# Decoder layer with chunked linear attention: x of later batches turned by VectorE, and chunk states multiplied as block-diagonal squares

## Chip, cores and metric

The kernel runs on one core of one Trainium2 chip. The metric is the device time of one execution in microseconds (us), less is better. The runs of a kernel are compared by their median.

## What is computed

x is 4 batches of 512 tokens and 512 features, all fp32. Three sublayers follow, each with a residual and a layer norm: linear attention with decay (16 heads of 32 features, in chunks of 128 tokens), cross attention over a context, and a gated feed-forward. The change lies in the first. Its core, cut:

```
q, k, v = silu(x @ Wq), silu(x @ Wk), silu(x @ Wv)        # [b, n, 16, 32]
def step(S, (qb, kb, vb)):                                # one chunk of 128 tokens
    scores  = einsum('bchd,bshd->bhcs', qb, kb) * D
    o_intra = einsum('bhcs,bshd->bchd', scores, vb)
    o_inter = einsum('bchd,bhde->bche', qb, S) * q_decay
    S_new   = chunk_decay * S + einsum('bshd,bshe->bhde', kb * k_decay, vb)
o = rms_norm_per_head(o * sigmoid((x @ Wg1) @ Wg2)) * norm_w
x = layernorm(x + o @ Wo)
```

## The kernel before

All engines walk the same written-out list of stages (`heads`, `outputs_and_values`, `first_batch_start`, `last_batch`), and each issues what is its part of a stage; semaphores join them. The list is the order of each queue, also of SyncE's, which issues the loads. Batch 0 starts in `first_batch_start`; then a loop runs three times, with the heads of batch b and the projections of batch b+1 (`nb`); the last batch is written out, and is interleaved with the first work of the cross attention and the feed-forward (stages named "X"), which fill the rest of the program.

A batch has four groups g of four heads (J = 4, 4 x 32 = 128 partitions) and C = 4 chunks of 128 tokens. For a group, TensorE computes:
- `scores`: k times q, 16 products (L1563), which VectorE multiplies with the decay into `probs` (L1726);
- the projection q of the next group (L1527, 12 matmuls: each fp32 value is split into a high and a low part, `xt_hi` and `xt_lo`, and three of the four cross products are computed), `state` (L1583: k decayed times v), and the projection k of the next group;
- `values` (L1477 to L1494): for each chunk c, 4 products of v and `probs`, one a head, on 32 columns of the array each (L1487), and for c >= 1 also 4 products of `state` and the decayed queries `qd`, one a head, on a 32x32 corner each (L1492); all add up in bank 4. After c = 1 the gate (L1590) comes between;
- `k_turned`: three transposes of k (L1573), which ScalarE decays into `kn` (L1453).

VectorE sums up the chunk states into `state` (L1736, L1739: [128, 3, 32]), then `gated` multiplies bank 4 with the gate into `og` (L1752) and turns it in 32x32 blocks into `ogt` (L1756). ScalarE squares (`osq`, L1444), VectorE sums (`ss_raw`, `ss_e`; L1761, L1763), GpSimd raises to the power of -1/2 (`rs`, L1365) and scales `ogt` (L1367), VectorE turns it back (`turned_back`, L1768), ScalarE takes the high part (`ot_hi`, L1465) and VectorE the low part (`ot_lo`, L1772). The output projection (L1625, `out`) reads these.

x of the next batch is turned in group 2: tile t (128 tokens) is loaded into `xy`, TensorE turns it with four transposes (L1508) into bank t % 2, ScalarE copies it to `xt_hi` (L1422) and VectorE takes the difference to `xt_lo` (L1712), its source in PSUM. Four such stages `x` stand between the values of group 2. q of the next batch waits for all of them (L1517). y (x once more, for the residual) is loaded into the same `xy` afterwards.

Between all this, `prep` rounds the feed-forward's weights to fp8 values, nine pieces a batch: VectorE makes `magic` (L1703, L1706), GpSimd adds and subtracts it (L1342, L1348). GpSimd also makes `qd` (L1359).

## Time and profile before

| | us |
|---|---|
| median of 3 runs | 618.97 |
| runs | 618.71, 618.97, 1261.74 |
| profiled execution, own time | 618.54 |
| its span | 616.6 |
| iteration of the loop over batches | 68.12 |
| heads of the last batch, from | 235.7 |

The profile's times count from the start of the span. The span is the stretch in which the engines work; 1.9 us of the execution lie around it. The loop's three iterations run from about 31 to 235 us. "Idle before" is the time that an engine stood still ahead of an instruction, with the one that released it behind the arrow. Matmuls are pipelined: the chain of waits counts from start to start, which is what one costs in a row.

### The profile page before, as it was taken

What the parts mean: (1) busy time and instruction counts of PE and PEld (TensorE: products, weight loads), DVE (VectorE), ACT (ScalarE), POOL (GpSimd) and SP (SyncE); (2) the same over time, 40 slices, a digit from 0 to 9 for tenths busy, and PEclk for the clock granted to TensorE, in tenths of its full rate; (3) what the DMA queues carried; (4) which work ended last, traced back from release to release, by engine and by line L of the source; (5) the groups of instructions that cost most, each with busy time, mean ns of one, the idle gap of its engine ahead of it and who ended that gap; (6) DMA issues with size and microseconds to landing.
All of it is one profiled execution on the core that took longest, in us unless ns stands there. A gap on an engine that the chain in (4) does not pass through costs nothing.

```text
span 616.6 us, 11857 instructions
## 1 busy us (share of the span) xinstructions
PE 599.8 (97%) x4353; PEld 361.6 (59%) x4353; DVE 435.5 (71%) x779; ACT 223.2 (36%) x442; POOL 339.2 (55%) x345
## 2 busy tenths in 40 slices
PE   5999999999999999999999999999999999999996
PEld 4776687677876787667555444454444544444443
DVE  4858867787777866888976976878567686564434
ACT  6443430343124331448736611257202563023310
POOL 4169685869659675766655574442424433246333
PEclk9999999999999999999999999999999999999999
DMA  7703212241213312622352846328453150510001
GB/s 206 204 19 105 86 53 103 65 139 34 79 57 102 102 34 103 165 94 53 104 86 44 154 80 147 142 42 156 75 103 135 33 120 15 105 55 31 0 1 69
DMA packets 128753, 53.94 MB, mean 87 GB/s; under 512 B 97360, under 2 KB 112720, under 8 KB 128720
## 3 DMA queue, kind: packets, MB, share of 16 engines
q1 hardware_dynamic: 127520, 52.99, 33.5%
q10 hardware_dynamic: 1200, 0.53, 0.3%
q8 instruction: 18, 0.29, 0.2%
q14 instruction: 15, 0.12, 0.1%
HBM read 38.82 MB, written 14.68 MB: 87 GB/s over the span
## 4 chain that ended last, share of the span: by engine, by line
PE 86%; DVE 6%; ACT 4%; POOL 1%; issue 1%; DMA 1%; DVEq 0%; POOLq 0%; ACTq 0%
PE bank L945 23%; PE bank L1527 14%; PE bank L959 13%; PE bank L858 8%; PE bank L1538 7%; PE bank L1625 6%; PE bank L1487 3%; PE bank L1563 3%; PE bank L1492 2%; PE bank L1508 2%; PE bank L1547 1%; PE bank L1573 1%; PE bank L1590 1%; PE bank L1583 1%; DVE fu L1149 1%
## 5 line engine op out<-in xcount | busy, mean ns | idle before, releaser
L945 PE MATMUL bank<-x2t_hi,wgu 128*128 128x512 f16 x384 | 145.7, 379 | 0.9 <-DVE fu L1149 0.9
L945 PE MATMUL bank<-x2t_lo,wgu 128*128 128x512 f16 x384 | 145.5, 379 | 0.0
L716 POOL TENSOR_TENSOR fu_lo<-fu,fu_hi 128x512 f16<-128x512 f32 x48 | 57.2, 1192 | 102.4 <-ACT fu_hi L821 102.3
L959 PE MATMUL bank<-wdn,fu_hi 128*128 128x512 bf16 (+2 forms) x204 | 73.6, 367 | 0.7 <-POOL wdn L720 0.7
L959 PE MATMUL bank<-wdn,fu_lo 128*128 128x512 bf16 (+2 forms) x204 | 73.5, 366 | 0.0
L1365 POOL TENSOR_TENSOR rs<-ss_e,neg_half 128x16 f32<-128x16 f32 x16 | 48.5, 3033 | 40.5 <-DVE ss_e L1763 40.5
L945 PEld LDWEIGHTS bank<-x2t_hi,wgu 128*128 128x128 f16 x384 | 37.5, 98 | 48.9 <-DVE fu L1149 2.7
L827 ACT ACTIVATE th<-bank,tanh_scale 128x512 f32<-128x512 f32 x48 | 32.8, 683 | 86.2 <-PE bank L945 86.2
L945 PEld LDWEIGHTS bank<-x2t_lo,wgu 128*128 128x128 f16 x384 | 37.6, 98 | 43.6
L1342 POOL TENSOR_TENSOR raw<-raw,magic 128x512 f32<-128x512 f32 x36 | 50.6, 1406 | 15.2 <-DVE magic L1706 15.2
L1144 DVE SCALAR_TENSOR_TENSOR tu<-th,bank 128x512 f32<-128x512 f32 x48 | 32.7, 682 | 19.6 <-ACT th L827 19.5
L1726 DVE TENSOR_TENSOR probs<-bank,decay 128x512 f32<-128x512 f32 x64 | 39.6, 682 | 4.0 <-PE bank L1563 4.0
L1149 DVE SCALAR_TENSOR_TENSOR fu<-bank,fuse_scale,tu 128x512 f32<-128x512 f32 x48 | 36.1, 751 | 9.1 <-PE bank L945 8.0
L687 POOL TENSOR_TENSOR ve<-mv,eps_tile 128x1 f32<-128x1 f32 x32 | 9.5, 298 | 48.7 <-DVE mv L1168 35.6
L959 PEld LDWEIGHTS bank<-wdn,fu_hi 128*128 128x128 f16 x204 | 19.9, 98 | 23.2 <-issue 1.2
L1348 POOL TENSOR_TENSOR wgu<-raw,magic 128x512 f32 (+1 forms) x24 | 31.2, 1300 | 3.8 <-POOL raw L1342 3.3
L821 ACT ACTIVATE fu_hi<-fu 128x512 f16<-128x512 f32 x48 | 29.9, 623 | 9.3 <-DVE fu L1149 9.3
L959 PEld LDWEIGHTS bank<-wdn,fu_lo 128*128 128x128 f16 x204 | 19.9, 98 | 22.1
L1772 DVE TENSOR_TENSOR ot_lo<-og,ot_hi 128x512 fp32r<-128x512 f32 x16 | 21.2, 1324 | 11.8 <-ACT ot_hi L1465 11.8
L1527 PE MATMUL bank<-xt_hi,wq_hi 128*128 128x512 f32 x64 | 26.4, 413 | 1.0 <-DVE xt_lo L1712 1.0
L728 POOL TENSOR_TENSOR y<-y,x2k 128x512 f32<-128x512 f32 x15 | 19.0, 1269 | 15.1 <-DVE y L1193 15.1
L1438 ACT ACTIVATE qf<-bank 128x512 f32<-128x512 f32 x16 | 9.6, 599 | 47.8 <-PE bank L1527 47.6
(223 smaller groups left out, 1388.8 us busy)
## 6 DMA issues: line engine op xcount, KB each, us to landing
xy<-in_x_dram SPq DMA_DIRECT2D x32, 256.0 KB, 4.3
x_scratch<-xy SPq DMA_DIRECT2D x16, 256.0 KB, 3.2
x1n<-x_scratch SPq DMA_DIRECT2D x16, 256.0 KB, 4.0
out_dram<-y SPq DMA_DIRECT2D x15, 256.0 KB, 2.0
raw<-in_L_ffn_gate_w_dram SPq DMA_DIRECT2D x12, 256.0 KB, 2.7
raw<-in_L_ffn_up_w_dram SPq DMA_DIRECT2D x12, 256.0 KB, 2.9
raw<-in_L_ffn_down_w_dram SPq DMA_DIRECT2D x12, 256.0 KB, 2.6
x1b<-x_scratch SPq DMA_DIRECT2D x48, 64.0 KB, 2.3
```

Of the source, the lines that this page charges most:

```text
L716: nc.gpsimd.tensor_tensor(fu_lo[:, f, :], fu[:, f % 2, :], fu_hi[:, f, :], ALU.subtract).then_inc(flo_done, 1)
L827: nc.scalar.activation(th[:, f % 2, :], bank[f % 2][:], ACT.Tanh, scale=tanh_scale[:, f:f + 1]).then_inc(th_done, 1)
L858: mm = nc.tensor.matmul(out_, a(k), bb(k), start=(k == 0 and q == 0), stop=(k == len(ks) - 1 and q == 2))
L945: mm = nc.tensor.matmul(bank[first_bank + f % 2][:], wgu[:, w, k, f * P:(f + 1) * P], xt[:, k, :], start=(k + q == 0), stop=(k == K - 1 an ...
L959: mm = nc.tensor.matmul(bank[4 + t % 2 + h][:, cols], fa[:, f, t * P:(t + 1) * P], wdn[:, f, cols], start=(f + q == 0), stop=(f == FT - 1 ...
L1149: nc.vector.scalar_tensor_tensor(out=fu[:, f % 2, :], in0=bank[2 + f % 2][:], scalar=fuse_scale[:, f:f + 1], in1=tu[:, f % 2, :], op0=ALU. ...
L1342: nc.gpsimd.tensor_tensor(piece, piece, magic[:, r % 2, :], ALU.add).then_inc(raw_added, 1)
L1365: nc.gpsimd.tensor_tensor(rs[:, g, :], ss_e[:, g, :], neg_half[:], ALU.pow).then_inc(rs_ready, 1)
L1527: mm = nc.tensor.matmul(bank[n % 2][:], wt["w" + name][:, k, g * P:(g + 1) * P], xt[:, k, :], start=(k + i == 0), stop=(k == K - 1 and i = ...
L1538: mm = nc.tensor.matmul(bank[n % 2][:], xt[:, k, t * P:(t + 1) * P], wt["wv"][:, k, :], start=(k + i == 0), stop=(k == K - 1 and i == 2))
L1625: mm = nc.tensor.matmul(bank[6 + c % 2][:], ot[:, k, c * P:(c + 1) * P], wt["wo"][:, k, :], start=(k + i == 0), stop=(k == K - 1 and i == 2))
L1726: nc.vector.tensor_tensor(probs[:, :, j, :], bank[SC_BANK[j]][:].rearrange("p (c s) -> p c s", c=C), decay[:, g, j, :].unsqueeze(1).to_bro ...
```

## The change

1. In the loop, x of the next batch is no longer loaded as four tiles of 128 tokens and turned by TensorE. SyncE loads it in blocks (`load_x_blocks`: 16 transfers of 32 partitions a batch, half of them at the scores of group 0 and half at those of group 1), so that a turn of 32x32 blocks by VectorE completes it (`x_turn`, four of 128x512 a batch, in place). ScalarE's `xt_hi` and VectorE's `xt_lo` then work on a k block of 128 features and all 512 tokens, with SBUF as source. q of the next batch waits for each k block by itself. Batch 0 stays as it was.
2. The three chunk states of a group are set into three 128x128 squares `state_sq`, with the four heads' 32x32 states on the diagonal and zeros elsewhere (written once by GpSimd). VectorE copies the first two heads' states, ScalarE the other two (`square`). A new stage `inter` multiplies each square with `qd` in one fp32 product for all heads, after the values of all four chunks.
3. The order: the sum of squares of group 2 and weight piece 4 move behind the probs, state and copies of group 3 (on VectorE, and the power on GpSimd likewise); the first v projection of the next batch moves ahead of `gated` of group 3, and `k_turned` too in all groups, which on ScalarE puts `kn` and v ahead of the squares `osq`.

```
@@ heads
                     st += [("q_decay",) + later, ("state", b, g)]
+                    if g == 3:
+                        st += [("norm_factors", b, 2), ("prep", b, 4)]
...
                     st.append(("k",) + later)
+                    x_step = g == G - 2 and nb is not None
+                    if not x_step:
+                        st.append(("square", b, g))
+                    if g == 2 and nb is not None:
+                        st.append(("x_turn", nb, 2))
                     if g >= 1:
                         st.append(("turned_back", b, g - 1))
+                    if g in (1, 2) and nb is not None:
+                        st.append(("x_turn", nb, 0 if g == 1 else 3))
                     for c in range(C):
                         if g == G - 2 and nb is not None:
                             st.append(("x", nb, c))
                         st.append(("values", b, g, c))
                         if c == 1:
+                            if x_step:
+                                st.append(("square", b, g))
                             st.append(("gate", b, g))
-                        if c == 1 and g >= 1:
+                        if g >= 1 and c == (1 if g != 2 or nb is None else C - 1):
                             st.append(("ot", b, g - 1))
-                    st += [("gated", b, g), ("k_turned",) + later, ("norm_factors", b, g), ("prep", b, (1, 3, 4, 6)[g])]
+                    st += [("inter", b, g), ("k_turned",) + later]
+                    if g == G - 1:
+                        st.append(("v", nb, 0))
+                    st.append(("gated", b, g))
+                    if g == 1 and nb is not None:
+                        st.append(("x_turn", nb, 1))
+                    if g != 2 or nb is None:
+                        st += [("norm_factors", b, g), ("prep", b, (1, 3, 4, 6)[g])]
@@ SyncE
+                def load_x_blocks(b, k):
+                    sp.wait_ge(x1_stored[k], 16 * b)
+                    for q in range(J):
+                        sp.dma_start(xyb[q * HD:(q + 1) * HD, k, :].rearrange("s (r e) -> s r e", e=HD),
+                                     x_blocks[b, k, q]).then_inc(x_blocks_loaded[k], 16)
...
+                    elif name == "scores" and a[0] < 2 and not isinstance(b, int):
+                        for k in (2 * a[0], 2 * a[0] + 1):
+                            load_x_blocks(b + 1, k)
@@ ScalarE
+                        if not isinstance(b, int):
+                            act.wait_ge(pa_ps, pa_result(b - 1, PA_USES - 1))
+                            act.wait_ge(x_turned, K * (b - 1) + t + 1)
+                            nc.scalar.activation(xt_hi[:, t, :], xyb[:, t, :], ACT.Copy).then_inc(xth_done, 1)
+                            return
...
+                    elif name == "square":
...
+                        act.wait_ge(b5_done, b5_read(b, b5_use("state", g)))
+                        act.wait_ge(og_done, 1 + b * G + g)
+                        for j in (2, 3):
+                            r = slice(j * HD, (j + 1) * HD)
+                            mm = nc.scalar.activation(state_sq[r, :, r], state[r, :, :], ACT.Copy)
+                        mm.then_inc(square_done, 1)
@@ TensorE
-                    if c >= 1:
-                        for j in range(J):
-                            r = slice(j * HD, (j + 1) * HD)
-                            mm = nc.tensor.matmul(bank[4][r, span], state[r, c - 1, :], qd[r, g % 2, c - 1, :],
-                                                  start=False, stop=True, skip_group_check=True)
...
+                def inter(b, g):
+                    pe.wait_ge(qd_ready, b * G + g + 1)
+                    pe.wait_ge(square_done, 1 + b * G + g + 1)
+                    pe.wait_ge(square_half, b * G + g + 1)
+                    for c in range(1, C):
+                        nc.tensor.matmul(bank[4][:, c * P:(c + 1) * P], state_sq[:, c - 1, :], qd[:, g % 2, c - 1, :],
+                                         start=False, stop=True, skip_group_check=True).then_inc(pv_done, 1)
...
+                            if name == "q" and g == 0 and not first_batch:
+                                pe.wait_ge(xt_done, xt_read(b, k))
@@ VectorE
+                    elif name == "x_turn":
+                        k = a[0]
+                        dve.wait_ge(x_blocks_loaded[k], 16 * J * b)
+                        nc.vector.transpose(xyb[:, k, :], xyb[:, k, :]).then_inc(x_turned, 1)
...
+                        if not isinstance(b, int):
+                            nc.vector.tensor_tensor(xt_lo[:, t, :], xyb[:, t, :], f32v(xt_hi[:, t, :]), ALU.subtract
+                                                    ).then_inc(xt_done, 1)
+                            return
...
+                        dve.wait_ge(b5_done, b5_read(b, b5_use("state", g)))
+                        for j in (0, 1):
+                            r = slice(j * HD, (j + 1) * HD)
+                            copied = nc.vector.tensor_copy(state_sq[r, :, r], state[r, :, :])
+                        copied.then_inc(square_half, 1)
```

Group 2 in VectorE's queue, from the turn back of group 1 to the probs of group 3, before (`xt_lo` of the next batch in pairs around `ot_lo`):

```order
L1768 STREAM_TRANSPOSE og<-ogt 128x512
...
L1712 TENSOR_TENSOR xt_lo<-bank,xt_hi 128x4x128
...
L1772 TENSOR_TENSOR ot_lo<-og,ot_hi 128x512
...
L1752 SCALAR_TENSOR_TENSOR og<-gt,bank 128x512
...
L1756 STREAM_TRANSPOSE ogt<-og 128x512
L1761 TENSOR_REDUCE ss_raw<-osq 128x16
L1763 TENSOR_SCALAR ss_e<-ss_raw 128x16
...
L1726 TENSOR_TENSOR probs<-bank,decay 128x4x128 x4
```

and after the change (line numbers of the changed kernel; the transposes of `xy` are `x_turn`):

```order
L1801 COPY state_sq<-state 32x3x32 x2
L1755 STREAM_TRANSPOSE xy<-xy 128x512
L1828 STREAM_TRANSPOSE og<-ogt 128x512
...
L1760 TENSOR_TENSOR xt_lo<-xy,xt_hi 128x512
...
L1832 TENSOR_TENSOR ot_lo<-og,ot_hi 128x512
...
L1812 SCALAR_TENSOR_TENSOR og<-gt,bank 128x512
...
L1816 STREAM_TRANSPOSE ogt<-og 128x512
L1778 TENSOR_TENSOR probs<-bank,decay 128x4x128 x4
...
L1801 COPY state_sq<-state 32x3x32 x2
L1821 TENSOR_REDUCE ss_raw<-osq 128x16
L1823 TENSOR_SCALAR ss_e<-ss_raw 128x16
```

The two copies and two turns of x come in ahead of `xt_lo`, which now stands four times in a row ahead of `ot_lo`, and the sum of squares of group 2 has moved from ahead of the probs of group 3 to behind them and that group's copies.

The end of a group in TensorE's queue, from the gate to the next scores, before:

```order
L1590 MATMUL bank<-g_st,wg_st 128x512
L1487 MATMUL bank<-probs,v 32x128 x4
L1492 MATMUL bank<-qd,state 32x128 x4
...
L1573 MATMUL bank<-ident,kf 128x128 x3
L1563 MATMUL bank<-qf,kf 128x128 x16
```

and after:

```order
L1634 MATMUL bank<-g_st,wg_st 128x512
L1528 MATMUL bank<-probs,v 32x128 x8
...
L1538 MATMUL bank<-qd,state_sq 128x128 x3
...
L1617 MATMUL bank<-ident,kf 128x128 x3
L1605 MATMUL bank<-qf,kf 128x128 x16
```

The pairs of value and state products (of c = 2 and c = 3) have become eight value products in a row, and three products of the full width behind them.

## Rows read from the trace of the kernel before

**Rows 1.** The page, part 1: busy time, share of the span, instructions.

```profile
PE 599.8 (97%) x4353; PEld 361.6 (59%) x4353; DVE 435.5 (71%) x779; ACT 223.2 (36%) x442; POOL 339.2 (55%) x345
```

**Rows 2.** Windows, an iteration and the last batch: us, busy by engine, PEclk, DMA.

```profile
99.00:167.00 68.00, 67.94 (x682) 50.06 (x681) 51.42 (x91) 20.74 (x45) 48.61 (x38) 1.00 0.25 81
235.00:285.00 50.00, 48.18 (x596) 33.49 (x596) 40.22 (x79) 21.18 (x45) 29.93 (x26) 1.00 0.42 121
```

**Rows 3.** The chain of waits through an iteration: start, us, what.

```profile
102.17 1.10 PE bank L1563 x32
...
106.55 0.57 PE bank L1487 x16
...
107.47 0.43 PE bank L1590
...
109.32 0.48 PE bank L1573 x3
...
127.78 0.44 PE bank L1508 x4
128.22 0.36 PE bank L1487 x8
...
131.54 0.59 PE bank L1508 x4
...
140.63 0.65 PE bank L1487 x16
...
156.69 10.88 PE bank L1625 x48
167.57 2.72 PE bank L1527 x12
```

**Rows 4.** Timeline of VectorE in that iteration: start, us, line, in brackets idle before.

```profile
113.15 2.48 DVE L1726 TENSOR_TENSOR probs<-bank,decay 128x512 f32<-128x512 f32 x4
...
116.99 1.38 DVE L1706 TENSOR_SCALAR magic<-magic 128x512 f32<-128x512 f32 x1
...
119.71 1.36 DVE L1772 TENSOR_TENSOR ot_lo<-og,ot_hi 128x512 fp32r<-128x512 f32 x1 [0.72 <-ACT ot_hi L1465]
...
125.05 2.48 DVE L1726 TENSOR_TENSOR probs<-bank,decay 128x512 f32<-128x512 f32 x4
...
127.66 0.53 DVE L1739 SCALAR_TENSOR_TENSOR state<-state,qdec,bank 128x32 f32<-128x32 f32 x2
...
137.65 2.48 DVE L1726 TENSOR_TENSOR probs<-bank,decay 128x512 f32<-128x512 f32 x4
...
142.79 0.70 DVE L1768 STREAM_TRANSPOSE og<-ogt 128x512 f32<-128x512 f32 x1
...
145.79 0.69 DVE L1752 SCALAR_TENSOR_TENSOR og<-gt,bank 128x512 f32<-128x512 f32 x1 [0.22 <-DVE ot_lo L1772]
...
154.71 0.70 DVE L1768 STREAM_TRANSPOSE og<-ogt 128x512 f32<-128x512 f32 x1
156.10 1.68 DVE L1772 TENSOR_TENSOR ot_lo<-og,ot_hi 128x512 fp32r<-128x512 f32 x1 [0.70 <-ACT ot_hi L1465]
```

**Rows 5.** Two lines by source: duration in ns min/median/max, first and last start.

```profile
L1668 DVE TENSOR_TENSOR wv_lo<-probs,wv_hi x4: 691/692/694, 15.2 to 18.4; 128x512 fp32r<-128x512 f32 x4
...
L1736 DVE COPY state<-bank x16: 181/181/183, 37.6 to 274.5; 128x32 f32<-128x32 f32 x16
```

**Rows 6.** Timeline of GpSimd in that iteration.

```profile
116.63 1.45 POOL L1342 TENSOR_TENSOR raw<-raw,magic 128x512 f32<-128x512 f32 x1
...
119.51 1.01 POOL L1359 TENSOR_TENSOR qd<-qf,qdec 128x384 f32<-128x384 f32 x1
...
148.90 3.05 POOL L1365 TENSOR_TENSOR rs<-ss_e,neg_half 128x16 f32<-128x16 f32 x1 [0.70 <-DVE ss_e L1763]
152.02 1.05 POOL L1367 TENSOR_TENSOR ogt<-ogt,rs 128x512 f32<-128x512 f32 x1
```

**Rows 7.** Timeline of SyncE's queue in a later stretch.

```profile
308.21 9.30 SPq L614 DMA_DIRECT2D x1b<-x_scratch  x16
```

More of the change, by code:

```diff
@@ L65 @@
 PA_USES = C + C + 2 * G
+PA_LATER = C + 2 * G
 B5_USES = 1 + 3 * G
@@ L195, in build @@
             wv_hi_done, wv_lo_done = sem("wv_hi_done"), sem("wv_lo_done")
+            x_blocks_loaded = [sem(f"x_blocks{k}_loaded") for k in range(K)]
+            x_turned = sem("x_turned")
             x_loaded = [sem(f"x{t}_loaded") for t in range(C)]
@@ L317, in last_batch @@
                     ("X", "loads")] + st[loads:ctx] + [("X", "ctx")] + st[ctx:] + [
-                    ("scores", b, g), ("probs", b, g), ("norm_factors", b, g - 1), ("X", "qk_hi"), ("state", b, g), ("X", "qk_lo"),
-                    ("prep", b, 4), ("values", b, g, 0), ("values", b, g, 1), ("gate", b, g), ("X", "en", 0, 1),
+                    ("scores", b, g), ("probs", b, g), ("X", "qk_hi"), ("state", b, g), ("norm_factors", b, g - 1), ("X", "qk_lo"),
+                    ("prep", b, 4), ("values", b, g, 0), ("values", b, g, 1), ("gate", b, g), ("square", b, g), ("X", "en", 0, 1),
                     ("turned_back", b, g - 1), ("ot_hi", b, g - 1), ("X", "soft", 0, 1), ("ot_lo", b, g - 1),
-                    ("X", "x1t", 0, 1), ("values", b, g, 2), ("values", b, g, 3), ("gated", b, g), ("X", "squares", 0),
+                    ("X", "x1t", 0, 1), ("values", b, g, 2), ("values", b, g, 3), ("inter", b, g), ("gated", b, g), ("X", "squares", 0),
                     ("X", "x1t_lo", 0, 1), ("X", "en", 2, 3), ("norm_factors", b, g), ("prep", b, 5), ("out_part", b, 0),
@@ L1272, in stage @@
                             load_raw(b + 1, 1)
+                    elif name == "scores" and a[0] < 2 and not isinstance(b, int):
+                        for k in (2 * a[0], 2 * a[0] + 1):
+                            load_x_blocks(b + 1, k)
                     elif name == "scores" and a[0] == 1:
-                        if not isinstance(b, int):
-                            for t in range(C):
-                                load_x(b + 1, t)
-                        else:
+                        if isinstance(b, int):
                             for t in range(C):
@@ L1455, in stage @@
                         mm.then_inc(b5_done, 1)
+                    elif name == "square":
+                        g = a[0]
+                        if isinstance(b, int) and b == 0 and g == 0:
+                            act.wait_ge(square_zero, 1)
+                        act.wait_ge(b5_done, b5_read(b, b5_use("state", g)))
[4 more added lines that the diff above has]
+                        mm.then_inc(square_done, 1)
                     elif name == "gate":
@@ L1480, in values @@
                         pe.wait_ge(probs_done, 1 + J * (b * G + g + 1))
-                    if c == 1:
-                        pe.wait_ge(qd_ready, b * G + g + 1)
-                        pe.wait_ge(b5_done, b5_read(b, b5_use("state", g)))
                     span = slice(c * P, (c + 1) * P)
@@ L1516, in stage @@
                         n = pa_use(name, g)
-                        if name == "q" and g == 0:
-                            pe.wait_ge(xt_done, xt_read(b, C - 1))
                         if name == "q" and g == G - 1 and isinstance(b, int):
@@ L1742, in stage @@
                                 ).then_inc((state_step, b5_done)[c // (C - 2)], 1)
+                        if isinstance(b, int) and b == 0 and g == 0:
+                            dve.wait_ge(square_zero, 1)
+                        dve.wait_ge(b5_done, b5_read(b, b5_use("state", g)))
[3 more added lines that the diff above has]
+                        copied.then_inc(square_half, 1)
                     elif name == "gated":
```

46 lines of the change are left out of this document (25 added, 21 removed).

## The prediction

> **What bounds the kernel now.** I read the page first: TensorE is busy for 97% of the span [rows 1]. Then the windows: one iteration of the loop over batches has TensorE busy for 67.94 of 68.00 us, VectorE for 51.42 and GpSimd for 48.61, at granted clock 1.00; in the stretch in which the last batch runs TensorE falls to 48.18 of 50.00 [rows 2]. Then the chain of waits: inside an iteration it is a row of TensorE pieces with nothing between them, and the scores of group 0 begin at 102.17 and those of the next batch at 167.57 + 2.72 = 170.29, 68.12 us later [rows 3]. So whatever TensorE is spared counts, as long as no other engine comes late. That is the second question, and the timeline of VectorE answers it [rows 4]: probs of group 1 begin at 113.15, of group 2 at 125.05, of group 3 at 137.65. These are 11.9 and 12.6 us apart. VectorE idles there only for 0.72 us ahead of each `ot_lo`, and as long again ahead of each sum of squares (while ScalarE makes its operand). It is the second engine at its limit: the probs of group 2 end about 127.5 and TensorE, done with the k projection at 127.78, needs them at 128.22 [rows 3, 4].
>
> **What TensorE is spared.**
> - The x transposes: four sets in an iteration, 0.44, 0.63, 0.44 and 0.59 us (first and last shown), 2.1 us; three iterations, 6.3 us [rows 3]. Batch 0 keeps its own.
> - The chunk states. A group now takes 109.32 - 106.55 = 2.77 us for values, gate and states. Without switching between the two shapes, the 16 instructions of c = 0 and 1 take 0.57, so the four value sets take 1.14; the gate stays 0.43 (its row is 107.47). What is new is three 128x128 by 128 fp32 products, two instructions each (the 16 instructions at 106.55 are 8 products). The trace has none of this shape. Bounds from the nearest rows: a 128x128 transpose takes 0.11 (four in 0.44) to 0.16 (three in 0.48), so 0.66 to 0.96 for six; a q projection's 12 matmuls of 512 columns in 2.72 give 0.23 each, 1.36 for six at worst [rows 3]. I take 0.80, midway between the two transposes, as the shape is theirs. A group then costs 1.14 + 0.43 + 0.80 = 2.37: 0.40 less, with bounds of 0.54 less and 0.16 more. Sixteen groups: 6.4 us.
>
> So 12.7 us leave TensorE, some 2.8 of them in the last batch or at risk there, and 2.1 + 1.6 = 3.7 in each iteration. If nothing were late, that would be the gain.
>
> **What VectorE takes over**, per iteration, each from the nearest row:
> - Four transposes of 128x512 at 0.70 (the one at 142.79) [rows 4]. Blocks 0 and 1 are put into the idle 0.72 ahead of `ot_lo` and the wait for the squares of group 1, and cost nothing. Blocks 2 and 3 stand in group 2 and cost 1.4.
> - Two copies of 32x96 for each group. The 128x32 copy of `state` takes 0.18 [rows 5]; I take 0.2 each, 0.4 with the wait for their own operand (bounds 0.25 to 0.6). That of group 0 falls into idle time; three count.
> - `xt_lo` four times, now with both operands in SBUF. Alone such an operation takes 0.69 [rows 5], as before. But `ot_lo`, of that form too, took 1.36 at 119.71 while GpSimd's `qd` ran from 119.51 to 120.52 [rows 4, 6]: it began work when `qd` was through. So a VectorE operation of this form is held up by one of GpSimd. GpSimd's work on the next weights and its q decay fall on the new `xt_lo`: 0 to 1.9 us, I take 0.9.
>
> The Trainium skill ("SBUF — State Buffer", Who interferes with whom) says that a VectorE instruction with two SBUF inputs and a GpSimd instruction that reads SBUF exclude each other entirely, whichever comes second waiting for the whole of the other. The trace agrees: `ot_lo` at 156.10 took 1.68 against 0.69 alone. By that rule the moved `xt_lo` speaks against the change, since its source was PSUM.
>
> ScalarE gets two copies for each group, some 0.5 us, and is busy for 20.74 of 68 now [rows 2]; only in group 2, where two `xt_hi` stand ahead of them, does the product of states wait for them, 0.1 us. The x blocks come in 16 transfers in place of 4 large ones, eight issued at the start of group 0 and eight after the third weight piece. The 16 like it that fetch x1 blocks later are issued in 9.30 us [rows 7], so eight take 4.7, and both halves land before their use. The last batch's stores and loads are as they were.
>
> **The walk through an iteration**, on the clock of the iteration that begins at 102.17.
> 1. Group 0 ends 0.40 earlier; probs of group 1 start at 112.75.
> 2. Group 1: +0.40 for the copies, the turned blocks hidden. Probs of group 2 start at about 125.0, end at 127.4; TensorE would be there at 127.78 - 0.80 = 126.98. It waits 0.4.
> 3. Group 2, from the start of probs: 2.40 + 0.75 (state: 0.18, and two dependent steps in 0.53) + 0.40 (copies) + 1.40 (blocks 2, 3) + 0.70 (turn back) + 2.8 (four `xt_lo`) + 0.9 (held up) + 0.9 (`ot_lo`) + 1.4 (gated and its turn) = 11.7. The sum of squares, its epsilon and a weight piece, 2.3 us with the wait, have been moved behind the probs of group 3. These start at 136.8 (before 137.65).
> 4. Group 3: the sum of squares of group 2 comes after probs, state and copies: 2.4 + 0.75 + 0.4 + 0.7 + 0.2 + the power on GpSimd 3.05 + its scaling 1.05 + 0.2 = 8.75 [rows 6] to the turn back of group 2 (before 142.79 - 137.65 = 5.14). Then 3.0 to `og` as before (145.79 - 142.79). From `og` to the turn back of group 3 took 8.92, but GpSimd was done at 153.07, 7.3 after `og`, and VectorE came late [rows 4, 6]; I take 7.3. Then 1.4 + 1.37 for `ot_lo`. Sum 21.8: `ot_lo` of group 3 is ready at 158.6.
> 5. TensorE starts group 3's values at 136.8 + 2.45, and 16.06 - 0.4 + 0.15 later the output projection (156.69 - 140.63 before), at 155.05. It needs that `ot_lo` 2.04 into it, at 157.1, and waits 1.5. From there 10.88 - 2.04 + 2.72 = 11.56 lead to the next scores: 170.2, against 170.29.
>
> So 3.7 us are spared and 3.6 come back as waits: 0.4 at group 2's values, 1.7 spread over gate, q and values of groups 2 and 3, 1.5 at the output. The critical path becomes VectorE and GpSimd, from the first `og` to the last `ot_lo`. Three iterations: -0.3.
>
> Last batch: groups 0 and 1 save 0.8, the copies of three groups cost VectorE, which is busy 40.22 of 50.00 us there [rows 2], up to 1.2; the kn products ahead of the squares on ScalarE give back up to 0.5. Together 0, within 1.5. The feed-forward after it is untouched. Own time of the profiled execution 618.54 - 0.3 = 618.2; the median of the runs is 0.43 higher: 618.6. I round to 618.5.
>
> **Bounds.** In an iteration: the hold-ups of `xt_lo` 0 to 1.9 (-0.9, +1.0), of the two late `ot_lo` (0.69, or 1.9 behind a GpSimd operation of 1.2, each: -1.4, +1.1), the copies (-0.4, +0.6), the product of states (-0.1, +0.6): not all at one end, so -2.2 to +2.3, three times, and 1.5 for the last batch: 611 to 626.
>
> **Rivals.**
> - A, VectorE keeps up. If operations never meet GpSimd's and the copies are nearly free, group 3's chain ends by TensorE's need, and 8 to 12.7 us are gained: 606.3 to 611. For it: VectorE is idle for 16 of 68 us. Against: little of that lies between 113 and 158.
> - B, slower: GpSimd's port. The copies bring the two weight operations of group 1 (the second took 1.38 at 116.99, as GpSimd's started at 116.63 [rows 4, 6]) behind GpSimd's start in place of ahead of it. That is 1.2 late at group 1's `og`; as GpSimd is fed later too, `xt_lo` and both `ot_lo` lose another 1.1. It decides once the first weight operation is more than 0.4 us later against GpSimd than now. 2.3 x 3 = 6.9: 625.
> - C, the full-width products are no cheaper (six at 0.23 or more, 1.36): +0.56 at the start of the chain, four times over: 621. TensorE's other 15 groups then only wait less.
>
> The Trainium skill ("VectorE: DVE Perf Modes", Mode 2×_2P) would take a copy into the mode that uses both ports only where the outermost dimensions are both even or equal; here source and target are 96 and 3. By that rule the copies don't meet GpSimd at all and A gains; no row here shows it.
>
> **How the numbers follow.** Forecast (gain given back, 613 to 622) 0.55; A 0.2; B 0.15; C 0.1. A measurement of this kernel tells about 2% from no change, and 2% is 12.4 us: faster than 606.6 needs nearly all of A, 0.05; slower than 631.4 needs more than B, 0.03; 0.92 between. The range of 8 in 10 is 610.5 to 625.5: it leaves out the better half of A and the far end of B.
>
> **What would show it.** In the new profile: (1) the product of states, three in a group, about 0.8 us; (2) an iteration of 66 to 70 us, where TensorE alone would need 64.4; (3) waits of TensorE on VectorE at values of group 2 and at the fourth block of the output projection, the latter the largest; (4) turn back of group 2 some 8.7 us behind probs of group 3; (5) `xt_lo` longer than 0.69 where GpSimd works. An iteration under 65.5 us would prove the walk wrong, most likely in step 4; `ot_lo` of group 3 in time at the output would show that. An iteration over 70.5 would mean a wait that I don't have.

## The result and the profile after

The changed kernel takes 624.68 us (median of 6 runs, 624.35 to 629.13) against 618.84 for the kernel before on the same chip: ratio 1.0113, 95% interval 1.0076 to 1.0150. So it is slower by 5.8 us, within the predicted range, and not near the predicted 618.5. The profiled execution took 624.35, its span is 622.4. Four of the six runs took 624.35 to 624.71 at a mean granted clock of 0.989 to 0.993, the other two 628.33 and 629.13 at 0.987 and 0.982, and no trace shows those two.

The page, part 1, and the windows over two iterations of the loop and the last batch; they answer to [rows 1, 2].

```profile
PE 592.2 (95%) x4017; PEld 365.3 (59%) x4017; DVE 449.3 (72%) x823; ACT 232.3 (37%) x474; POOL 339.8 (55%) x346
...
104.00:172.00 68.00, 64.50 (x562) 49.83 (x559) 54.65 (x103) 22.19 (x52) 48.31 (x38) 0.97 0.29 74
172.00:241.00 69.00, 65.96 (x594) 50.73 (x593) 54.33 (x104) 22.90 (x53) 48.84 (x39) 0.98 0.31 81
241.00:290.00 49.00, 43.48 (x504) 32.91 (x503) 40.85 (x82) 23.57 (x53) 28.71 (x24) 0.97 0.39 108
```

TensorE is no longer busy all the time: 64.50 of 68.00 us where it was 67.94 of 68.00. It was spared work, and now stands idle at times. The scores of group 0 begin at 33.80, 102.86, 172.63 and 241.66 (timeline of TensorE), so the three iterations take 69.06, 69.77 and 69.03 us in place of 68.1. That is 3.5 us; the last batch takes 82.9 from there to the first wait of the feed-forward (324.59) in place of 80.5 (318.82), 2.4 us; the rest is as long as before. For what TensorE waits, with us in total, times and the longest:

```profile
PE bank L1528 <- DVE probs L1778: 9.3, 7, 2.7
...
PE bank L1669 <- DVE ot_lo L1832: 3.0, 3, 1.1
PE bank L881 <- DVE qk_lo L1034: 2.3, 1, 2.3
```

All three are waits for VectorE, the first at the values of a group, the second at the fourth block of the output projection. So VectorE's timeline is read next, in the second iteration; it answers to [rows 4].

```profile
114.29 2.48 DVE L1778 TENSOR_TENSOR probs<-bank,decay 128x512 f32<-128x512 f32 x4
...
117.47 0.50 DVE L1801 COPY state_sq<-state 32x96 f32<-32x96 f32 x2
118.00 1.34 DVE L1747 TENSOR_SCALAR magic<-raw 128x512 uint32<-128x512 uint32 x1
119.37 1.43 DVE L1750 TENSOR_SCALAR magic<-magic 128x512 f32<-128x512 f32 x1
...
123.68 0.69 DVE L1812 SCALAR_TENSOR_TENSOR og<-gt,bank 128x512 f32<-128x512 f32 x1 [0.22 <-DVE ot_lo L1832]
...
127.45 2.48 DVE L1778 TENSOR_TENSOR probs<-bank,decay 128x512 f32<-128x512 f32 x4
...
132.97 3.85 DVE L1760 TENSOR_TENSOR xt_lo<-xy,xt_hi 128x512 fp32r<-128x512 f32 x4
...
137.65 0.69 DVE L1812 SCALAR_TENSOR_TENSOR og<-gt,bank 128x512 f32<-128x512 f32 x1 [0.22 <-DVE ot_lo L1832]
...
139.00 2.45 DVE L1778 TENSOR_TENSOR probs<-bank,decay 128x512 f32<-128x512 f32 x4
...
144.31 0.42 DVE L1747 TENSOR_SCALAR magic<-raw 128x512 uint32<-128x512 uint32 x1
...
147.86 0.71 DVE L1828 STREAM_TRANSPOSE og<-ogt 128x512 f32<-128x512 f32 x1 [2.67 <-POOL ogt L1395]
149.28 1.82 DVE L1832 TENSOR_TENSOR ot_lo<-og,ot_hi 128x512 fp32r<-128x512 f32 x1 [0.70 <-ACT ot_hi L1509]
151.32 0.69 DVE L1812 SCALAR_TENSOR_TENSOR og<-gt,bank 128x512 f32<-128x512 f32 x1 [0.22 <-DVE ot_lo L1832]
...
158.69 0.71 DVE L1828 STREAM_TRANSPOSE og<-ogt 128x512 f32<-128x512 f32 x1 [1.21 <-POOL ogt L1395]
160.10 0.69 DVE L1832 TENSOR_TENSOR ot_lo<-og,ot_hi 128x512 fp32r<-128x512 f32 x1 [0.70 <-ACT ot_hi L1509]
```

And GpSimd's beside it; it answers to [rows 6].

```profile
116.77 1.05 POOL L1395 TENSOR_TENSOR ogt<-ogt,rs 128x512 f32<-128x512 f32 x1
117.78 1.28 POOL L1370 TENSOR_TENSOR raw<-raw,magic 128x512 f32<-128x512 f32 x1
119.25 1.27 POOL L1376 TENSOR_TENSOR wgu<-raw,magic 128x512 f32 x1 [0.19 <-POOL raw L1370]
...
143.65 3.05 POOL L1393 TENSOR_TENSOR rs<-ss_e,neg_half 128x16 f32<-128x16 f32 x1 [2.32 <-DVE ss_e L1823]
...
149.26 1.28 POOL L1376 TENSOR_TENSOR wgu<-raw,magic 128x512 f32 x1 [0.18 <-POOL raw L1370]
```

The pair at 118 is what matters. GpSimd's operation on the weights started at 117.78 and ended at 119.06. VectorE's first one on the next piece started at 118.00, 0.22 behind it, and took 1.34, to 0.28 behind its end; the same operation takes 0.42 at 144.31. The second one, at 119.37, again came just behind a GpSimd operation (119.25) and took 1.43. Before, VectorE's first one started ahead of GpSimd's `raw` at 116.63 [rows 6]:

```profile
116.21 0.75 DVE L1703 TENSOR_SCALAR magic<-raw 128x512 uint32<-128x512 uint32 x1
```

and GpSimd's scaling of `ogt`, which ran until 116.67:

```profile
115.62 1.05 POOL L1367 TENSOR_TENSOR ogt<-ogt,rs 128x512 f32<-128x512 f32 x1
```

It ended 0.29 behind the scaling, as the caught one now ends 0.28 behind GpSimd's operation. So it had only the end of the scaling to wait for, and GpSimd's `raw` came behind it (1.45 there, 1.28 now). The second operation was caught already [rows 4, 6]. Measured from the start of `probs` 1, GpSimd's `raw` comes at 3.48 before and 3.49 now, VectorE's first operation at 3.06 before and 3.71 now: 0.42 ahead has become 0.22 behind. The two copies (0.50 at 117.47) and the step that they wait for make up this 0.65.

### The profile page after: what moved, and what is told of

Its sections match the earlier page's. It is cut to its first block, busy times and chain, and to the rows that moved or that the text cites. A ratio compares the mean times of both kernels' runs of the same rounds, so it can differ in the third digit from the quotient of the medians.

```text
span 622.4 us, 11431 instructions
## 1 busy us (share of the span) xinstructions
PE 592.2 (95%) x4017; PEld 365.3 (59%) x4017; DVE 449.3 (72%) x823; ACT 232.3 (37%) x474; POOL 339.8 (55%) x346
## 4 chain that ended last, share of the span: by engine, by line
PE 56%; DVE 25%; POOL 6%; ACT 5%; issue 4%; DMA 2%; DVEq 0%; SPq 0%; POOLq 0%; ACTq 0%
PE bank L968 23%; PE bank L982 13%; PE bank L881 9%; DVE probs L1778 5%; PE bank L1669 3%; POOL rs L1393 3%; PE bank L1569 3%; DVE ot_lo L1832 3%; DVE xt_lo L1760 2%; PE bank L1580 2%; DVE og L1812 2%; DVE ss_raw L1821 2%; DVE magic L1747 2%; DVE ogt L1816 1%; DVE og L1828 1%
## 5 line engine op out<-in xcount | busy, mean ns | idle before, releaser
L1370 POOL TENSOR_TENSOR raw<-raw,magic 128x512 f32<-128x512 f32 x36 | 47.5, 1320 | 18.9 <-DVE magic L1750 18.8
L1528 PE MATMUL bank<-probs,v 128*32 128x128 f32 x512 | 21.3, 283 | 9.3 <-DVE probs L1778 9.3
L1387 POOL TENSOR_TENSOR qd<-qf,qdec 128x384 f32<-128x384 f32 x16 | 18.3, 1142 | 17.1 <-ACT qf L1472 17.0
```

Of the source, the lines that this page charges most:

```text
L1370: nc.gpsimd.tensor_tensor(piece, piece, magic[:, r % 2, :], ALU.add).then_inc(raw_added, 1)
```

## How the loop's time is divided

In nearly all kernels here the distances between VectorE's starts of `probs` (masked scores) and `og` (gated output) in groups 1 to 3 recur within 0.05 us from the second iteration to the third, so they say where an edit acts. The first and the last row of the table vary more, by up to 1.1 us in these kernels. The table is worked out from the timelines of VectorE, third iteration, start to start. The two stretches `og` 0 to `probs` 1 and `og` 1 to `probs` 2 are 3.76 each in every kernel. The runs named there are told of below. In the column "piece 4 back" the last row and the iteration contain a stretch at half the granted clock (see experiment 5).

| us | before | changed | copies behind weights | states alone | x alone | copies by ScalarE | piece 4 back | norm 2 first |
|---|---|---|---|---|---|---|---|---|
| `probs` 0 to `og` 0 | 6.04 | 5.68 | 5.69 | 5.68 | 6.05 | 5.34 | 5.90 | 5.90 |
| `probs` 1 to `og` 1 | 8.13 | 9.39 | 8.14 | 9.38 | 8.14 | 8.15 | 8.15 | 8.14 |
| `probs` 2 to `og` 2 | 8.85 | 10.19 | 10.22 | 10.07 | 10.06 | 10.05 | 10.05 | 10.05 |
| `og` 2 to `probs` 3 | 3.75 | 1.36 | 1.36 | 3.75 | 1.35 | 1.36 | 3.76 | 2.93 |
| `probs` 3 to `og` 3 | 8.14 | 12.30 | 12.32 | 9.39 | 11.68 | 11.66 | 8.14 | 10.46 |
| `og` 3 to the next `probs` 0 | 25.65 | 22.58 | 22.60 | 25.39 | 22.62 | 23.40 | 26.25 | 22.68 |
| iteration | 68.09 | 69.03 | 67.86 | 71.19 | 67.42 | 67.49 | 69.78 | 67.68 |

Against before, the changed kernel wins 3.1 us behind `og` 3 and 2.4 ahead of `probs` 3, and loses 1.3, 1.3 and 4.2 in groups 1, 2 and 3.

## The experiments

The kernel before took 618.62, 618.61 and 618.41 us in the three sets of runs. Line numbers in the rows are those of the kernel shown. "Kernel 4" and "run 4" mean the kernel of experiment 4, and so on.

**1. The copies of group 1 behind the weight operations** (e1). Theory P is the port: the copies push the weight operations behind GpSimd's start.

```
@@ VectorE, stage state
-    copy state_sq of heads 0, 1
+    if g != 1: copy state_sq of heads 0, 1
@@ heads, g == 1
     ("prep", b, 2)
+    ("half", b, 1)          # the same two copies
```

> The changed kernel with one thing moved: in group 1 VectorE's two copies of states stand behind the two operations of weight piece 2, in place of ahead of them. The number and kind of operations are the same. Theory P (in group 1 the copies bring VectorE's two weight operations behind GpSimd's, each then waits for a whole operation of GpSimd): the first weight operation takes about 0.75 again in place of 1.34 us, the two together 2.1 in place of 2.8, group 1's og comes about 1 us earlier, and TensorE's wait at group 2's values falls from 1.75 to about 0.7 us; iterations about 1 us shorter, 620 to 621.5 in all. Theory W (the added VectorE work itself costs the time, wherever it stands): no change, 624 to 625.5.

Measured: 621.93 us (620.05 to 623.25), ratio 1.0046 [1.0033, 1.0058]. VectorE in group 1:

```profile
116.35 0.75 DVE L1758 TENSOR_SCALAR magic<-raw 128x512 uint32<-128x512 uint32 x1
117.13 1.38 DVE L1761 TENSOR_SCALAR magic<-magic 128x512 f32<-128x512 f32 x1
118.44 0.49 DVE L1740 COPY state_sq<-state 32x96 f32<-32x96 f32 x2
```

The same work in another order is 2.7 us faster (the time is 0.4 above theory P's range, far from theory W's); `probs` 1 to `og` 1 takes 8.14 again. The three iterations take 203.9 us in this trace, against 207.9 in the changed kernel and 204.3 before: the loop gains 4.0, and 0.6 ahead of it and 1.1 in the last batch are lost again. The copies themselves (0.49) do not lengthen this stretch at all: they go into the wait for ScalarE's high part. So in group 1 the cost is the order and not the work. The last batch takes 84 us; there the chain from `probs` 1 to `og` 1 stayed at 10.5 us, as `ot_lo` (1.81) was caught in the place of the weight operation, and `probs` 2 to `og` 2 took 8.36 in place of 7.67, beside a stretch at half the granted clock (266.2 to 269.9) that the changed kernel doesn't have there.

**2. The squares alone, x as before** (e2). x stays turned by TensorE, the old order stays; only `square`, the two copies and `inter` are new.

> The kernel before with the squares alone: x is loaded and turned by TensorE as before, the sum of squares of group 2 stays ahead of group 3's probs, kn stays behind the squares osq. Theory P: the squares carry the loss, since the port is lost in group 1 as in the changed kernel (weight operations 1.3 and 1.4): TensorE saves 1.3 us an iteration and waits more than it saves; 621 to 625. Theory X (the x part carries the loss, by xt_lo behind GpSimd and two more transposes in group 2, and by the late sum of squares): 614 to 618, as the squares save 0.3 us a group.

Measured: 628.16 us (626.61 to 630.40), 1.0147 [1.0130, 1.0164]; slower than expected. VectorE's first weight operation is caught in group 1 and in group 3 (1.33 at 145.85), so these two stretches are 1.25 longer; that of group 2 is 1.2 longer as well, from the second iteration on. And what was not expected: TensorE waits for ScalarE's `kn`, which in the old order stands behind the squares `osq` that come later now.

```profile
PE bank L1605 <- ACT kn L1462: 8.1, 4, 2.7
...
PE bank L1567 <- ACT kn L1462: 3.8, 3, 1.3
```

So the reordering of `k_turned` and the first v projection is probably a part that the squares need; no run has the squares with that order and x as before. By itself, this half of the change costs 9.5 us.

**3. x alone** (e3). The blocks and the new order stay; the states are multiplied on 32x32 corners as before, nothing is copied.

> The changed kernel without the squares: x in blocks turned by VectorE and the changed order, the states multiplied head by head as before. Theory P: weight operations of group 1 keep their old lengths (0.75 and 1.38), TensorE waits little at group 2's values; iteration about 67.1, 615 to 617.5. Theory X: 621 to 625, TensorE waits 1 us or more at group 2's values or at the output projection.

Measured: 619.04 us (617.73 to 619.70), 1.0002 [0.9993, 1.0012]. The weight operations of group 1 take 0.75 and 1.38, but the expected gain isn't there:

```profile
129.80 4.35 DVE L1747 TENSOR_TENSOR xt_lo<-xy,xt_hi 128x512 fp32r<-128x512 f32 x4
...
145.96 1.83 DVE L1811 TENSOR_TENSOR ot_lo<-og,ot_hi 128x512 fp32r<-128x512 f32 x1 [0.70 <-ACT ot_hi L1499]
```

The four `xt_lo` take 4.35 instead of 2.8 alone, and `ot_lo` in group 3 takes 1.83. The three iterations together are 1.1 us shorter than before, but the first scores begin 0.7 later and the last batch takes 81.4 in place of 80.5, so the profiled span is 0.5 longer (617.1 and 616.6). Nothing is left of the 6.3 us that TensorE is spared, and the time lies above theory P's range and below theory X's.

**4. All four copies by ScalarE** (e4).

```
@@ ScalarE, stage square
-    for j in (2, 3):
+    for j in range(J):
@@ VectorE, stage state: its two copies removed
```

> The changed kernel with all four copies of states on ScalarE (0.28 us each) and none on VectorE. Theory P and W both: VectorE's chain is 0.5 us shorter in groups 1, 2 and 3, and under P the port is won again in group 1. P: first weight operation 0.75 again, iterations 2.5 us shorter, 616 to 618.5. W: 1.5 us shorter, 619.5 to 621. The product of states waits up to 0.6 us longer for ScalarE in group 2.

Measured: 617.71 us (617.04 to 618.62), 0.9986 [0.9977, 0.9996]. As expected, and 7.0 us faster than the changed kernel. ScalarE takes 1.14 to 1.16 for the four, and TensorE now waits for them (up to 1.0 us, expected 0.6):

```profile
PE bank L1537 <- ACT state_sq L1498: 4.0, 8, 1.0
PE bank L1668 <- DVE ot_lo L1824: 2.4, 3, 0.8
```

With this edit the last batch, too, is nearly as long as before (81.4 us): from `probs` 1 to `og` 1 it takes 9.13 there, as before 9.15, against 10.63 in the changed kernel.

**5. Is it the granted clock?** (e5) In the changed kernel the granted clock falls to 0.50, which is 1.2 GHz, after TensorE has waited 1.75 us at group 2's values, in two of the three iterations (131.6 to 135.4 and 200.0 to 203.4), and after the 2.27 us at `qk_lo` in the last batch. The rows are of the changed kernel, timeline of TensorE: a product of states at full clock and what follows it, then group 2's values and product, then the last batch.

```profile
109.56 0.94 PE L1538 MATMUL bank<-qd,state_sq 128*128 128x128 f32 x6
110.33 0.49 PE L1617 MATMUL bank<-ident,kf 128*128 128x128 f32 x3
...
129.98 0.65 PE L1528 MATMUL bank<-probs,v 128*32 128x128 f32 x16 [1.75 <-DVE probs L1778]
...
131.65 1.59 PE L1538 MATMUL bank<-qd,state_sq 128*128 128x128 f32 x6
...
281.75 0.65 PE L881 MATMUL bank<-qk_hi 128*128 128x512 f32 x1 [2.27 <-DVE qk_lo L1034]
```

The six instructions of a product took 1.59 there and 0.94 in group 0. The experiment fills the two waits:

```
@@ TensorE, values, g == 2, in the loop, ahead of the wait for probs
+    for _ in range(10): transpose(bank[4][:, 0:P], ident[:], ident[:])
@@ TensorE, last batch, ahead of the wait for qk_lo
+    for _ in range(14): transpose(bank[4][:, 2*P:3*P], ident[:], ident[:])
```

> The changed kernel, with idle TensorE time filled: ten 128x128 transposes of the unit matrix ahead of the wait for group 2's masked scores in the loop's iterations (the wait was 1.75 us), and fourteen ahead of the wait for qk_lo in the last batch (2.27 us). They add work to the output of nothing. Theory C (the half clock of some 4 us that followed each of these waits is an effect of the idle stretch, and in the loop it lies behind VectorE's xt_lo, in the last batch it is on the path): no half clock at 131 to 135 and 282 to 285, the six products after the wait for qk_lo in about 1.5 us instead of 2.80, time 622.5 to 624. Rival (the clock was on the path in the loop as well, some 2 us in two of three iterations): 618.5 to 621. Rival (the clock falls for another reason): the half clock stays and the time is 624 to 626.

Measured: 625.16 us (624.56 to 626.48), 1.0105 [1.0086, 1.0124]. In this kernel the third chunk of the last batch's last group stands on top of the unit matrix that the second edit wrote, so its output is not the layer's; the amount of work is the same. The windows over the same stretches:

```profile
104.00:172.00 68.00, 64.81 (x580) 49.66 (x574) 54.69 (x103) 22.19 (x52) 48.30 (x38) 1.00 0.29 74
172.00:241.00 69.00, 66.12 (x603) 50.72 (x603) 54.28 (x104) 22.79 (x53) 48.88 (x39) 1.00 0.31 81
```

In the loop the clock is at 1.00 and the iterations take 69.05, 69.46 and 69.02: nothing is gained (the second by 0.3), since VectorE's `xt_lo` sets when group 2 ends. So in the loop of the changed kernel the half clock is an effect of the waits and costs at most 0.3 us.

The last batch is another matter. The products after the wait for `qk_lo` took 1.50 instead of 2.58, but the batch's length rose from 82.9 to 84.0. A half clock now stands earlier, from 269.0 to 272.3, behind a wait of 2.69 us at group 2's values, which is as long in the changed kernel and was followed there by full clock. The eight transposes behind it, first in kernel 5 and then in the changed kernel:

```profile
269.96 1.97 PE L896 MATMUL bank<-ident,cn 128*128 128x128 f32 x8
...
269.77 1.09 PE L896 MATMUL bank<-ident,cn 128*128 128x128 f32 x8
```

`probs` 2 to `og` 2 took 8.24 in place of 7.67, and the products at `qk_lo` began 1.03 later than before the edit; then `ot_lo` took 1.71 in place of 1.01. Theory C expected 622.5 to 624 and failed, but for the last batch this run settles nothing: it moved the half clock and did not remove it.

Nor is a half clock free everywhere. The last kernel of experiment 9 (e10) has it in its second iteration behind a wait of 1.75 us at group 3's values, and not in its third, behind the same wait. Its product of states in both:

```profile
143.82 1.65 PE L1539 MATMUL bank<-qd,state_sq 128*128 128x128 f32 x6
...
212.65 0.94 PE L1539 MATMUL bank<-qd,state_sq 128*128 128x128 f32 x6
```

`og` 3 to the next `probs` 0 takes 24.08 in the second and 22.69 in the third, and every other stretch is the same within 0.06; VectorE's wait for the first output tile is 2.70 us in the one and 1.35 in the other. So behind group 3's values, where TensorE's projections come next, one such stretch costs 1.4 us. Where the changed kernel's two slower runs lost their 4 us, no trace shows.

**6. Where the edge lies: one copy by VectorE, three by ScalarE** (e8).

> VectorE makes one of its two copies (0.24 us), ScalarE the other three. Theory P (the copies bring group 1's two weight operations behind GpSimd's start by about 0.1 us more than there is room, and a weight operation behind GpSimd costs 0.6 and again what follows it; it is a race with a sharp edge): with 0.25 us less ahead of it the first weight operation takes 0.75 again and not 1.34, time 618 to 620.5. Rival (the cost is the sum of the copies themselves, in proportion): the first operation's time is of no account, and half of the 7.0 us between the changed kernel and the one with all copies by ScalarE comes back: 620.8 to 621.5 with the operation at 1.34.

Measured: 618.37 us (616.74 to 620.64), 0.9991 [0.9980, 1.0002]. VectorE's two operations, and GpSimd's `raw` beside them:

```profile
116.85 0.46 DVE L1747 TENSOR_SCALAR magic<-raw 128x512 uint32<-128x512 uint32 x1
117.35 1.38 DVE L1750 TENSOR_SCALAR magic<-magic 128x512 f32<-128x512 f32 x1
...
116.98 1.46 POOL L1370 TENSOR_TENSOR raw<-raw,magic 128x512 f32<-128x512 f32 x1
```

The first operation starts 0.13 ahead of GpSimd's, where it was 0.22 behind, and takes 0.46 (expected 0.75: it starts later, and ends as in the other kernels that win the race, 3.8 behind `probs` 1). One copy of 0.25 us less, and 6.3 us are gone. The price is not in proportion to the work; theory P's race has a sharp edge, and the changed kernel stands just beyond it. No run took GpSimd's operation itself away; that it is what VectorE waits for rests on the starts and lengths shown here.

**7. What the moved order is worth** (e7). On kernel 4, group 2's norm factors and weight piece 4 go back ahead of group 3's masked scores.

```
@@ heads
-    if g == 3:
-        st += [("norm_factors", b, 2), ("prep", b, 4)]
...
-    if g != 2 or nb is None:
-        st += [("norm_factors", b, g), ("prep", b, (1, 3, 4, 6)[g])]
+    st += [("norm_factors", b, g), ("prep", b, (1, 3, 4, 6)[g])]
```

> All four copies by ScalarE, and group 2's norm factors and weight piece 4 back where the kernel before has them, ahead of group 3's masked scores. Theory M (the change moved them because VectorE reached the masked scores of group 3 too late; moved, they meet ot_lo of group 2 beside a GpSimd weight operation and the output projection waits 2.4 us in all): the masked scores of group 3 come 1.8 us later, group 3's values wait for them 1 to 1.5 us per iteration, the output's waits fall below 1 us, time 618 to 620.5. Rival (the move bought nothing): 616 to 617.5.

Measured: 625.03 us (623.26 to 626.73), 1.0108 [1.0077, 1.0139]: 7.3 us slower than kernel 4, more than expected. Its four runs took 623.26, 623.34, 626.72 and 626.73, so this size is known to some 2 us only. The waits of TensorE in it:

```profile
PE bank L1526 <- DVE probs L1775: 9.6, 8, 2.6
PE bank L1535 <- ACT state_sq L1496: 4.0, 8, 0.9
```

VectorE's stretches of group 3 are 3.76 and 8.14 as before the change, the waits at the output are gone, and yet it is the slower kernel: TensorE waits up to 2.6 us at the values of group 3, and the stretch behind `og` 3, in which VectorE waits for TensorE's outputs, is 26.25. Part of that is the half clock that follows these waits (144 to 147.5 and 212 to 216); in the first iteration, which has neither, the stretch is 24.98. So the move is needed where x is turned by VectorE. It doesn't remove the chain of group 3; it shifts it to where TensorE has other work.

**8. Only the norm factors back** (e9, and e11 the same on the changed kernel).

```
@@ heads
-        st += [("norm_factors", b, 2), ("prep", b, 4)]     # g == 3
+        st += [("prep", b, 4)]
...
+    if g == 2 and nb is not None:
+        st += [("norm_factors", b, g)]
```

> All four copies by ScalarE, and of the two pieces of work that the change moved behind group 3's masked scores, group 2's norm factors go back ahead of them; weight piece 4 stays behind. Theory V (VectorE's chain sets the loop; with the copies by ScalarE it takes 1.36 us from gated output 2 to masked scores 3 and 11.67 us from there to gated output 3, of which 2.67 is a wait for GpSimd's factors): the first becomes about 3.0, the second 8.5 to 9.5, VectorE's wait for the scaled output of group 2 is gone, and TensorE waits 1 to 1.5 us for masked scores 3; time 616 to 617.5. Rival T (TensorE's wait at the values costs more than VectorE's chain gives): 618.5 to 621.

> The changed kernel as it is (two copies by VectorE), with group 2's norm factors ahead of group 3's masked scores and weight piece 4 behind. Theory V (12.3 us from masked scores 3 to gated output 3 in the changed kernel, 1.36 ahead of them, 13.66 together; before 8.14 and 3.75, 11.89 together): together 12 to 12.7, time 620.5 to 623.5 against 624.7. Rival T (TensorE pays at the values what VectorE's chain gives): 624 to 627.

Measured: 619.60 us (618.37 to 620.82), 1.0019 [1.0008, 1.0030], and on the changed kernel 626.05 (624.41 to 629.14), 1.0127 [1.0096, 1.0157]: 1.9 and 1.4 more than without the edit, the second within the noise. Theory V had the first stretch right (2.94, expected 3.0), the second not: 10.46, expected 8.5 to 9.5, as VectorE's weight operations now lie beside GpSimd's and are caught there:

```profile
142.56 1.22 DVE L1748 TENSOR_SCALAR magic<-raw 128x512 uint32<-128x512 uint32 x1
143.82 1.40 DVE L1751 TENSOR_SCALAR magic<-magic 128x512 f32<-128x512 f32 x1
```

Theory V falls: the two stretches together are 13.4 in place of 13.0, so VectorE gives nothing, and TensorE's waits for `probs` rise from 2.3 to 7.0 us in all. The times lie in rival T's ranges.

**9. The load of weight piece 8** (e6). In the changed kernel VectorE stands for this load in each iteration, a wait that the timeline of before does not have: GpSimd finishes piece 6 at 161.93 in the second iteration (155.99 before), so the slot is free later, and the load is there at 164.7.

```profile
95.42 0.43 DVE L1747 TENSOR_SCALAR magic<-raw 128x512 uint32<-128x512 uint32 x1 [1.24 <-DMA raw<-in_L_ffn_down_w_dram]
```

The edit moves `("prep", b, 8)` behind `("norm", b, 0)` on kernel 4.

> All four copies by ScalarE, and VectorE's two instructions on weight piece 8 moved from behind the first output tile's statistics to behind the second one's norm. Theory R (in the run with the copies by ScalarE, 617.7, VectorE stood 0.9 to 1.0 us per iteration for the load of that piece, in order, with two output tiles' work behind it, and this delays the end of the iteration): no wait for the load there, 615.5 to 617. Rival (the wait was slack, since VectorE catches up before the next group's masked scores): 617.3 to 618.3. Rival, slower: piece 8 done later holds up the load of the next iteration's piece 0, and the wait moves there: 618 to 619.5.

Measured: 617.39 us (616.70 to 619.23), 0.9979 [0.9968, 0.9990]. The wait is gone, and the time is in the range of the rival that called it slack: 0.3 less than kernel 4, with overlapping intervals. The two stretches around it (`og` 3 to `probs` 0 to `og` 0) go from 28.7 to 28.4. The same edit on kernel 8:

> The kernel above (copies by ScalarE, group 2's norm factors first), with weight piece 8 behind the second output tile's norm as well. Theory V with R: 0.2 to 0.3 us an iteration under the run without the second edit, as that edit gave before (617.7 to 617.4): 615.5 to 617. Rival T: 618 to 620.5.

Measured: 620.25 us (617.94 to 621.00), 1.0020 [1.0009, 1.0031]; nothing gained. The load is no cause of the loss that shows.

Kernels 4 and 9 (its edit on kernel 4) are the best here, 0.14% and 0.21% under the kernel before. That is a real but tiny gain from work on TensorE that was forecast to be 12.7 us less.

## Why the prediction was wrong

The forecast was that 3.7 us an iteration are spared and 3.6 come back as waits. The wrong step is 2 of the walk, where the copies were entered as 0.40 us of work in group 1 and the weight operations behind them as unchanged. The same steps, start to start, with what the third iteration shows:

| | forecast | measured | off by |
|---|---|---|---|
| scores 0 to `probs` 1 (step 1) | 10.58 | 10.69 | 0.11 |
| `probs` 1 to `probs` 2 (step 2) | 12.25 | 13.15 | 0.90 |
| `probs` 2 to `probs` 3 (step 3) | 11.8 | 11.55 | -0.25 |
| `probs` 3 to the next scores 0 (steps 4, 5) | 33.4 | 33.64 | 0.24 |

- Step 2 is 0.9 off in each iteration, and runs 1, 4 and 6 show that this is the race with GpSimd. With the same copies behind the weight operations (run 1) the three iterations take 203.9 us, where the forecast has 3 times 68.03 = 204.1 and the changed kernel 207.9: this one order is the whole of the loop's error. The race costs 1.25; the 0.40 entered for the copies didn't show where the race was won. It was in the prediction as rival B, with the right mechanism and place, a chance of 0.15, and 625. B spoke of both weight operations, but by its own rows the second was caught already (1.38), and only the first was left to lose. Its number came near in part by luck: it had nothing from the last batch, which brought 2.4 us, and 6.9 from the loop, which brought 3.5. Its threshold, 0.4 us later against GpSimd, lay exactly on the forecast's own value for the copies. They took 0.53 from start to start of what follows, and moved the first weight operation by 0.65. A step whose forecast equals the threshold of a rival should have been given even odds, not 0.15.
- The spared work was right in kind: the six instructions of a state product take 0.94 with the last one's pipeline and 0.77 to the next start (109.56 to 110.33), forecast 0.80. Values, gate and states of that group take 2.44 to the next transposes, 2.77 before (forecast 2.37). Rival C falls.
- Steps 3 and 4 held closely, step 4 in part by luck. The turn back of group 2 came 8.86 behind `probs` 3 (forecast 8.75), `og` 3.46 later (3.0; `ot_lo` caught, 1.82), the turn back of group 3 7.37 behind that (7.3), and `ot_lo` of group 3 ended 21.8 behind `probs` 3 (21.8). The 0.46 too little for the first `ot_lo` stands against 0.68 too much for the last, which was entered as caught (1.37) and ran free (0.69 at 160.10). The output projection waited 1.0 to 1.1 (1.5).
- The waits at group 2's values were 1.75 in place of 0.4, as they contain step 2's error. So they were the largest, and not those at the output, as the third sign had it. Iterations of 69.0 to 69.8 lie within the second sign's 66 to 70, which therefore didn't tell the forecast from rival B.
- Rival A, VectorE keeps up, did not come. It rests on the operations not meeting GpSimd's; `xt_lo` took 3.85 for four, 4.35 in kernels 3 and 4.
- The last batch was put at 0, within 1.5; it cost 2.4. By the distances there, `probs` 1 to `og` 1 rose by 1.5 (9.15 to 10.63, the same race) and `probs` 3 to `og` 3 by 1.3 (10.54 to 11.86). With the copies on ScalarE the first is 9.13 and the second 11.22, and the batch 81.4 in place of 82.9: 1.5 of the 2.4 hangs on the copies. Step 2's race was not carried over to this batch, though the same stages stand there.
- The second iteration was 0.8 us longer than the third (69.77 and 69.03). VectorE came late to its first `probs` (2.5 us behind the scores' start, 1.2 elsewhere), behind the wait for piece 8's load and a last norm that took 1.25 at 104.20, just behind GpSimd's `qd` at 104.15, and 0.55 at 172.90. That this load would be late was not foreseen. What makes only this iteration late isn't settled: run 9 removed the wait and took off 0.3.

The sum: 3 times 1.0 from the table, 0.8 and 2.4 make 6.2, and the forecast of -0.3 becomes 5.9; measured 5.8.

The Trainium skill ("SBUF — State Buffer", Who interferes with whom), by whose rule a VectorE instruction with two SBUF inputs and one of GpSimd exclude each other, fits `ot_lo` at 149.28 (1.82) beside 149.26. The prediction gave only this half of the rule. The weight operations at 118.00 and 119.37 have one input tensor, and they were caught as well: the same section has `tensor_scalar` among the operations that take the shared ports when they run in a 2-port mode. The trace agrees with that for GpSimd's operations on 128x512, but not for its power: `magic` at 144.31 took 0.42 in the middle of one (143.65 to 146.70), and the measurement decides. The page on performance modes ("VectorE: DVE Perf Modes", Mode 2×_2P, in the Trainium skill) led to rival A: by its rule the copies don't meet GpSimd. The trace agrees as far as it goes: the pair at 117.47 took 0.50 while GpSimd's scaling ran (116.77 to 117.82), as in run 1 at 118.44 (0.49). But that decided nothing, for it was not the copies that were caught but what stood behind them.

## What to carry to other kernels

Where operations of two engines hold each other up, as those of VectorE and GpSimd here, a short operation is not priced by its length but by what it pushes behind the other engine's start. Look for long operations on both engines that begin within half a microsecond of each other, note which is first, and treat an edit ahead of either as a coin toss worth the whole operation (here 1.25 us from 0.25 us of copying in each iteration, and about as much in the last batch). Work taken off a saturated engine is worth only the slack of the next one: here a forecast of 12.7 us less on TensorE became 1.2 at best.

## What the runs showed of the hardware

- The granted clock fell to half behind waits of TensorE of 1.75 to 2.7 us, but not behind each: in the changed kernel not behind the 1.76 us at 60.19 and the 2.69 us at 269.42. What it costs depends on who is awaited next: nearly nothing behind group 2's values (the clock was 0.97 and became 1.00 in kernel 5, without a gain), 1.4 us behind group 3's (e10).
- GpSimd's power on 128x16, 3.05 us at 143.65, does not hold VectorE: `magic` at 144.31, in the middle of it, took 0.42.
- In the loop, the distance from `probs` 1 to `og` 1 takes two values over all kernels here, 8.14 or 9.39 within 0.02, with nothing between. This race gives a step and not a spread.
